# Removing the part along v: from three GpSimd products and a VectorE reduction per tile to eight fused VectorE operations

**Profile.** The page is one execution under the profiler, slowest core; times in us unless marked ns, Lnnn a source line. Parts: engine busy times, 40 slices in busy tenths (PEclk is TensorE's granted clock), DMA queues, the critical chain, the costliest instruction groups (busy, mean ns, idle before and its releaser), DMA issues.

```text
span 3792.7 us, 57812 instructions; the slowest of 8 cores (3767.8 to 3792.7 us)
## 1 busy us (share of the span) xinstructions
PE 3486.8 (92%) x18424; PEld 1680.4 (44%) x18424; DVE 2489.9 (66%) x3260; ACT 1228.3 (32%) x2310; POOL 1098.4 (29%) x1044
## 2 busy tenths in 40 slices
PE   6878788965799799999999999999999999999999
PEld 4545454544333244444444444444443444444444
DVE  5645545454234888888888888888885655555554
ACT  4478687855211123333333333333221000000000
POOL 2365656564444832222222222222221000000000
PEclk9999999978899899999999999999999999999999
DMA  6376776678443345555555555554336855885664
GB/s 158 101 193 212 213 207 198 205 188 233 157 145 107 116 122 163 157 158 161 167 167 165 157 162 167 165 156 147 99 110 216 284 180 188 267 293 188 194 192 142
DMA packets 181739, 663.60 MB, mean 175 GB/s; under 512 B 19664, under 2 KB 19984, under 8 KB 161472
## 3 DMA queue, kind: packets, MB, share of 16 engines
q1 hardware_dynamic: 172992, 637.61, 53.6%
q0 software_dynamic: 8448, 22.25, 3.7%
HBM read 605.95 MB, written 75.50 MB: 180 GB/s over the span
## 4 chain that ended last, share of the span: by engine, by line
PE 66%; DVE 9%; POOL 8%; issue 7%; DMA 6%; ACT 2%; DVEq 0%; POOLq 0%; ACTq 0%; SPq 0%
PE accps L1552 35%; PE accps L1876 21%; PE accps L767 4%; PE gps L641 3%; DMA xreg<-W_down 2%; DMA pw<-W_gate 2%; POOL xreg L1759 2%; POOL rab L1317 1%; POOL rab L1347 1%; POOL yb L1321 1%; DVE c L913 1%; DVE st L827 1%; DMA pw<-W_up 1%; DMA pw<-xb 1%; PE yps L739 1%
## 5 line engine op out<-in xcount | busy, mean ns | idle before, releaser
L1552 PE MATMUL accps<-slabB,slabA 128*128 128x512 bf16 x4096 | 931.1, 380 | 7.3 <-DVE slabA L1482 7.3
L1552 PEld LDWEIGHTS accps<-slabB,slabA 128*128 128x128 bf16 x4096 | 401.8, 98 | 496.0 <-issue 17.1
L1759 POOL TENSOR_TENSOR xreg<-slabA,xreg 128x512 bf16<-128x512 f32 x128 | 189.4, 1492 | 939.6 <-DVE xreg L1656 864.7
L1876 PE MATMUL accps<-slabB,xreg 128*128 128x512 bf16 x2048 | 448.2, 381 | 8.5 <-DVE xreg L1784 5.8
L641 PE MATMUL gps<-wq,slabA 128*128 128x512 bf16 (+1 forms) x2048 | 425.1, 334 | 27.5 <-DVE qb L887 22.7
L1876 PE MATMUL accps<-slabA,xreg 128*128 128x512 bf16 x2048 | 443.5, 379 | 1.0 <-DVE xreg L1784 1.0
L1552 PE MATMUL accps<-xreg,slabA 128*128 128x512 bf16 x1536 | 368.2, 383 | 23.4 <-DVE slabA L1656 11.6
L1472 DVE SCALAR_TENSOR_TENSOR slabA<-xreg,scl,slabA 128x1024 bf16<-128x1024 f32 x248 | 368.7, 1487 | 26.5 <-DVE slabA L1469 0.9
L1782 DVE TENSOR_SCALAR xreg<-xreg,scl 128x2048 bf16<-128x2048 f32 x128 | 165.6, 1294 | 331.3 <-PE accps L1876 233.9
L1552 PE MATMUL accps<-slabA 128*128 128x512 bf16 x1536 | 364.1, 380 | 18.1 <-ACT xreg L1627 13.3
L1175 ACT ACTIVATE pring<-sps 128x512 bf16<-128x512 f32 x508 | 297.8, 602 | 115.6 <-PE sps L707 112.7
(11 more groups left out here) (217 smaller groups left out, 4010.0 us busy)
## 6 DMA issues: line engine op xcount, KB each, us to landing
xreg<-W_down SPq DMA_DIRECT2D x128, 1024.0 KB, 6.1
pw<-W_up SPq DMA_DIRECT2D x128, 512.0 KB, 5.1
pw<-W_gate SPq DMA_DIRECT2D x128, 512.0 KB, 5.2
xreg<-W_down SPq DMA_DIRECT2D x128, 512.0 KB, 6.8
xreg<-W_up SPq DMA_DIRECT2D x124, 512.0 KB, 5.3
xreg<-W_gate SPq DMA_DIRECT2D x124, 512.0 KB, 5.1
hid_scr<-xreg SPq DMA_DIRECT2D x128, 256.0 KB, 7.5
slabB<-hid_scr SPq DMA_DIRECT2D x8, 2048.0 KB, 13.0
```

What stands on the lines that cost most here:

```text
L1552: mm = e.matmul(out, w[:, k * 128:(k + 1) * 128], a[:, k * 512:(k + 1) * 512], start=start and k == 0, stop=stop and k == 7, skip_group_ch ...
L1759: e.tensor_tensor(hst[q][row][:, half, :], silu[q][c], gout[c], ALU.mult).then_inc(S["hidden"], 1)
L1876: mm = e.matmul(bank(2 * dd + b), dtern[m % 3][:, k * 128:(k + 1) * 128], hslot[c][:, (16 * b + k) * 512:(16 * b + k + 1) * 512], start=(c ...
```

**Starting point.**

| | before |
|---|---|
| median of 3 runs | 3796.12 us (3790.42 to 3884.11) |
| profiled execution | 3794.28 us, span of its slowest core 3792.7 us |
| spans of the 8 cores | 3767.8 to 3792.7 us |
| TensorE busy | 3486.8 us, 92% |
| VectorE busy | 2489.9 us, 66% |
| GpSimd busy | 1098.4 us, 29% |
| ScalarE busy | 1228.3 us, 32% |

**Reference program.**

```python
attn = jax.nn.softmax(scores, axis=-1)
y = jnp.einsum('bkgts,bksd->bkgtd', attn, v)
...
norm = jnp.sqrt(jnp.sum(v_bt * v_bt, axis=-1, keepdims=True))
vn = (v_bt / jnp.maximum(norm, 1e-12))[:, :, :, None, :]
proj = jnp.sum(y_g * vn, axis=-1, keepdims=True) * vn
y_out = (y_g - proj).reshape(bsz, seqlen, dim)
out = y_out @ Wproj + y_out @ p_A @ p_B
```

**Patch.** A tile's part along v is taken off by VectorE alone: four operations that multiply by v and by the inverse square and accumulate the sum over the row, then four that multiply v by that sum and subtract. They are issued one slot after `start` or more, and the transposes four slots later still (six in the fourth group). GpSimd keeps the masks and the rotations. Two quantizations and a weight sum at the start of up and gate stand ahead of the last block's statistics instead of behind them.

```diff
@@ Slots.fill
+        def tile_go(n):
+            u = tiles.pop(0)[1]
+            if u % 4 in waiting:
+                y_turn(n, waiting[u % 4])
+            self.put("finish", n, u)
+            waiting[u % 4] = u
+            turns.append((n + (6 if n >= per * (HKV - 1) else 4), "y", u))
...
-            else:
-                tile_step(n, "finish") or tile_step(n, "product")
...
-            step = entry or tile_step(n, "reduce")
+            step = entry
+            if tiles and tiles[0][0] <= n and (not entry or tiles[0][0] < n - 1):
+                tile_go(n)
+                step = True
...
             for u in ends:
                 while len(tiles) >= 2:
-                    tile_go(n, tiles[0], True)
+                    tile_go(n)
                 self.put("start", n, u)
-                tiles.append([n + late(n, 1), "product", u])
+                tiles.append((n + 1, u))
@@ vector_attention
-            def reduce(u):
+            def finish(u):
+
                 c = c1[:, u % 2 * 4:u % 2 * 4 + 4]
-                e.wait_ge(S["product"], u + 1)
-                if u >= 2:
-                    e.wait_ge(S["finish"], 2 * (u - 2) + 1)
-                e.reduce_sum(c, tm, axis=AX.X).then_inc(S["reduce"], 1)
-                e.wait_ge(S["reduce"], 2 * u + 1)
-                e.tensor_scalar(c, c, wv[:, u % NV:u % NV + 1], -1.0, ALU.mult,
-                                ALU.mult).then_inc(S["reduce"], 1)
+                v = vf[:, u % NV, :]
+                e.wait_ge(S["start"], 2 * u + 2)
+                if u >= 4:
+                    e.wait_ge(S["y_turn"], u - 3)
+                for h in range(4):
+                    product = e.scalar_tensor_tensor(
+                        ybs[u % 4][:, h, :], t1s[u % 2][:, h, :], wv[:, u % NV:u % NV + 1], v,
+                        ALU.mult, ALU.mult, accum_out=c[:, h:h + 1])
+                product.then_inc(S["along"], 1)
+                e.wait_ge(S["along"], u + 1)
+                for h in range(4):
+                    last = e.scalar_tensor_tensor(ybs[u % 4][:, h, :], v, c[:, h:h + 1],
+                                                  t1s[u % 2][:, h, :], ALU.mult, ALU.subtract,
+                                                  reverse1=True)
+                last.then_inc(S["finish"], 1)
@@ gpsimd_attention
-            def finish(u, last):
...
-                e.tensor_tensor(tm, vb, c, ALU.mult).then_inc(S["finish"], 1)
...
-                e.tensor_tensor(ybs[u % 4], t1s[u % 2][:], tm, ALU.add).then_inc(S["finish"], 1)
...
-                for u in SL.get("product", n):
-                    vb = vf[:, u % NV, :].unsqueeze(1).to_broadcast([128, 4, 128])
-                    e.wait_ge(S["start"], 2 * u + 2)
-                    tm_free(e, last)
-                    e.tensor_tensor(tm, t1s[u % 2][:], vb, ALU.mult).then_inc(S["product"], 1)
@@ vector_up_gate
             weight_sum(e, 0, 4)
+            quantize(e, 4)
+            quantize(e, 5)
+            weight_sum(e, 1, 0)
             vector_stats(e, NB - 1)
-            quantize(e, 4)
+            quantize(e, 6)
             for r in range(4):
                 vector_apply_last(e, r)
-            quantize(e, 5)
-            weight_sum(e, 1, 0)
             empty(0, 0)
-            quantize(e, 6)
             weight_sum(e, 1, 1)
```

More of the change, by code:

```diff
@@ L43 @@
     NAMES = ("unit_out", "y_out", "unit_turn", "y_turn", "square_q", "square_k", "rms", "sums",
-             "scale", "rotate", "product", "reduce", "reduce_late", "finish", "finish_late",
-             "start", "abs_act", "abs_dve", "weigh")
+             "scale", "rotate", "finish", "start", "abs_act", "abs_dve", "weigh")
     def __init__(self):
@@ L175, in fill @@
             if entry:
-                reduce_before(n)
                 self.put("rotate", n, entry[2])
                 turns.append((n + 5, "unit", entry[2]))
-            else:
-                tile_step(n, "finish") or tile_step(n, "product")
             ends = []
@@ L247 @@
 SEMAPHORES = (
-    "abs_act", "abs_down", "abs_dve", "apply", "bm0", "bm1", "combo", "copied", "cs2", "cst",
[3 rows of a table removed]
[L252 to L256, removed]
[2 rows of a table removed]
+    "abs_act", "abs_down", "abs_dve", "along", "apply", "bm0", "bm1", "combo", "copied",
+    "cs2", "cst", "dl0", "dl1", "dl2", "down", "down_scale", "dquant", "dw0", "dw1", "dw2",
+    "evict", "exp", "finish", "flag", "gain", "gmax", "gv", "half", "hd0", "hd1", "hd2",
+    "hd3", "hd4", "hd5", "hd6", "hd7", "hidden", "hl0", "hl1", "hl2", "hl3", "hs0", "hs1",
+    "hs2", "hs3", "large_dve", "large_pe", "last_dve", "last_pool", "lowrank", "mask", "mm",
+    "msq", "ol0", "ol1", "ol2", "ol3", "ol4", "ol5", "os0", "os1", "os2", "os3", "os4", "os5",
+    "out", "pab", "padd", "pool_stat", "proj", "psq", "psum", "pw0", "pw1", "pw2", "quant",
+    "rms", "rotate", "scale", "scl", "scores", "set", "silu", "square", "start", "stat",
+    "sums", "total", "tots", "unit", "unit_out", "unit_turn", "value", "var", "wc0", "wc1",
[2 rows of a table added]
     "xnT_act", "xnT_dve", "xo0", "xo1", "xo2", "xo3", "xo4", "xrstd", "xs0", "xs1", "xshift",
@@ L361, in build_program @@
                   for i in range(2)]
-        tm = rab[:, 0:512].rearrange("p (h c) -> p h c", h=4)
         vf_h = sb("vf", [128, NV * 128], F32)
@@ L524, in after_attention @@
         def after_attention(e):
-            e.wait_ge(S["finish"], 2 * NU)
+            e.wait_ge(S["finish"], NU)
             e.wait_ge(S["rotate"], 3 * NU)
@@ L714, in tensor_attention @@
                     bank_wait(e, SL.turn_before["y", u])
-                    e.wait_ge(S["finish"], 2 * u + 2)
+                    e.wait_ge(S["finish"], u + 1)
                     for h in range(3):
@@ L952, in vector_attention @@
                     unit_scale(e, u)
-                for u in SL.get("reduce", n):
-                    reduce(u)
+                for u in SL.get("finish", n):
+                    finish(u)
                 for m in SL.get("abs_dve", n):
@@ L958, in vector_attention @@
                                     ALU.add, apply_absolute_value=True).then_inc(S["abs_dve"], 1)
-                for u in SL.get("reduce_late", n):
-                    reduce(u)
                 for u in SL.get("start", n):
@@ L967, in vector_attention @@
                     if u >= 2:
-                        e.wait_ge(S["finish"], 2 * (u - 2) + 2)
+                        e.wait_ge(S["finish"], u - 1)
                     e.tensor_tensor(t1s[u % 2][:].rearrange("p (b h) c -> p b h c", b=2),
@@ L1140, in unit_square_k @@
             if u >= NV:
-                e.wait_ge(S["finish"], 2 * (u - NV) + 1)
+                e.wait_ge(S["finish"], u - NV + 1)
             e.activation(vf[:, u % NV, :], G[:, bk * 512 + 128:bk * 512 + 256],
@@ L1272, in gpsimd_front, with unit_rotate @@
                 if k >= 2:
[L1273 to L1287, removed]
+                    unit_rotate(e, k - 2)
+        def unit_rotate(e, u):
             g, t, s = u // NT, TO[u % NT], u % 2
@@ L1292, in unit_rotate @@
             e.wait_ge(S["scale"], 4 * u + 2)
-            tm_free(e, last)
+            if u:
+                e.wait_ge(S["rotate"], 3 * u - 1)
             e.tensor_tensor(ra.rearrange("p h (a c) -> p h a c", a=2), q4, cb, ALU.mult)
@@ L1308, in gpsimd_attention @@
         def gpsimd_attention(e):
-            last = "rotate", NT - 1
-            def finish(u, last):
-                c = c1[:, u % 2 * 4:u % 2 * 4 + 4].unsqueeze(2).to_broadcast([128, 4, 128])
-                vb = vf[:, u % NV, :].unsqueeze(1).to_broadcast([128, 4, 128])
-                e.wait_ge(S["reduce"], 2 * u + 2)
-                if last[0] != "product" or last[1] > u:
-                    tm_free(e, last)
-                e.tensor_tensor(tm, vb, c, ALU.mult).then_inc(S["finish"], 1)
-                e.wait_ge(S["finish"], 2 * u + 1)
-                if u >= 4:
-                    e.wait_ge(S["y_turn"], u - 3)
-                e.tensor_tensor(ybs[u % 4], t1s[u % 2][:], tm, ALU.add).then_inc(S["finish"], 1)
             for n in range(SL.n_slots):
@@ L1337, in gpsimd_attention @@
                 for u in SL.get("rotate", n):
[L1338 to L1342, removed]
-                for u in SL.get("product", n):
-                    vb = vf[:, u % NV, :].unsqueeze(1).to_broadcast([128, 4, 128])
-                    e.wait_ge(S["start"], 2 * u + 2)
-                    tm_free(e, last)
-                    e.tensor_tensor(tm, t1s[u % 2][:], vb, ALU.mult).then_inc(S["product"], 1)
[L1348 to L1351, removed]
+                    unit_rotate(e, u)
                 if n == SL.per * (HKV - 1) + 2:
```

**Outcome.** New time over old: 0.9915, so faster.

The changed kernel took 3760.55 us (median of 6 runs), the kernel before 3793.81 us beside it: ratio 0.9915, 95% interval 0.9901 to 0.9928.

The account below looks back on a forecast made before the run. TensorE was taken to bound nearly the whole kernel, so the gain is what its waits lose: 3796 - 30 (transposes) - 3 (fourth group) - 4 (up and gate) = 3759 us, with 8 chances in 10 between 3732 and 3788 us.

Parts of the forecast that it names:

- TensorE loses 50.3 us in groups 1 to 3 at the transposes: Attention up to about 820 us: TensorE waits 30.2 + 20.1 us because GpSimd's last operation on the tile has not ended.
- about 60% of it, 30 us: First three groups of attention: 60% of the 50.3 us of transposes' waits counted as won, 30 us.
- removes the hand-overs to GpSimd and gives the transposes four slots: Finished tiles in attention: three GpSimd operations and a VectorE reduction between them go, and transposes get four slots.
- eight operations of 0.3 to 0.4 us: VectorE, each tile: eight operations over 128 elements, 2.4 to 3.2 us a tile, estimated from rows of 64 and 256 elements.
- the old reduction and its small scaling: VectorE's work replaced in each tile: a 0.68 us reduction and small scaling, making the change some 1.5 us more a tile.
- VectorE is about half busy: Attention: under 100 us added in all; part returns as waits for the division or a unit's scaling.
- The rival in the prediction: Short tiles at each group's start: VectorE late, 1.5 us at 64 tiles, nothing won, 3892 us; over 2% slower given 0.03.
- 3 us in the fourth group: Fourth group of attention, its end set by weight panels (44.4% of chain DMA): 3 us of the finishing operations' share won.
- 4 us at the start of up and gate: Quantizations moved ahead fill about 6 of VectorE's 8.8 idle us; one further delays the last block's normalisation; 4 us won.

**Why the prediction came out right, and which of its steps did not hold.**

The prediction was 3759 us (3732 to 3788); 3760.55 us was measured, ratio 0.9915 (0.9901 to 0.9928). The main cause of the gain is that TensorE no longer stands at the transposes of a finished tile until the tile's result is there (45.3 us before, 4.7 us after, in groups 1 to 3, mean of 8 cores), and for that it was enough to issue the transposes later. With their lead over the result raised from three slots to four in the kernel before, and the part along v left on GpSimd, the kernel took 3766.65 and 3770.39 us where the unchanged one took about 3805 (ratio 0.990), and its third group ended 33.8 us earlier; the whole change brought 30.3 us there.

What the 42 tiles from the 4th to the 46th transposes took, in us, mean of 8 cores, one trace each (the first and the third row are from one chip, the others from another). TensorE works off nearly the same products in all of them, and the cores whose traces have all their records agree within 3 us:

| | stretch | TensorE's waits | its busy time | granted clock |
|---|---|---|---|---|
| kernel before | 562.1 | 74.1 | 486.5 | 0.957 |
| before, with a lead of four slots | 530.4 | 51.7 | 476.8 | 0.975 |
| changed kernel | 533.6 | 58.4 | 473.7 | 0.976 |
| changed, old order at up and gate | 536.8 | 59.4 | 475.9 | 0.970 |
| changed, with a lead of three slots | 549.7 | 72.6 | 475.6 | 0.970 |
| changed, the four summing operations twice | 598.0 | 98.9 | 498.0 | 0.932 |
| changed, GpSimd busy as before | 617.6 | 116.5 | 500.2 | 0.922 |

- Said: TensorE loses 50.3 us in groups 1 to 3 at the transposes, and about 60% of it, 30 us, will be won, the rest coming back through VectorE's added work. The size held, 30.3 us, but not the way to it, so its closeness is in part luck. The waits at the transposes fell by about 90%, while TensorE's waits as a whole fell by only 15.7 us (74.1 to 58.4); the other 12.8 us of the stretch are its own products, at a granted clock of 0.976 instead of 0.957, which the prediction has no term for. And most of what came back was not VectorE's added work: with a lead of four slots alone, where VectorE got nothing more to do, all waits fell by only 22.4 us (to 51.7), since TensorE then met others, such as 6.9 us for the next weights (0.2 before). That the clock follows from the waiting is not shown by a run of its own; in these seven rows it is lowest where TensorE waits longest.
- Said: the change wins this because it removes the hand-overs to GpSimd and gives the transposes four slots. The second half alone suffices, the first half alone does not: with the move to VectorE and the lead of three slots kept, 31.0 us of the wait for the tile's result stayed and the kernel took 3778.94 and 3792.07 us (ratio 0.995). At three slots the move is worth 11.8 us at the end of group 3 (798.4 against 810.2 us, across two chips). At four it is worth nothing or costs a little: 784.9 against 776.4 us on the same chip. Counted from the division, the changed kernel's transposes even stand a little earlier than before, 5.8 slots behind it on average instead of 6.6, and 7.8 with the lead of four alone: VectorE's way to the result takes fewer slots, and part of the lead is made of these.
- The lead in the schedule is a least value. With four written in the kernel before, nine tiles whose waits had been the longest (2.5 to 3.8 us, 30.3 of the 50 us) were issued six slots behind, as the scheduler keeps transposes two slots apart; the waits that one slot more covered were the short ones. In the changed kernel these nine tiles have four slots, and no transposes of its groups 1 to 3 wait over 1.1 us for the result on the slowest core, so there the shorter way through VectorE may have helped. Which of the two it was for them was not run.
- Said: eight operations of 0.3 to 0.4 us, 2.4 to 3.2 us a tile, 1.5 us more than the old reduction and its small scaling. The operations took 0.34 to 0.35 us (median), and with accumulator reads of 0.08 us and collisions with GpSimd 2.75 us a tile. But the old work was mis-sized, at 0.68 us and a little: the scaling of four columns took 0.52 us on average, and the reduction stood 60.2 us at the head of VectorE's queue for GpSimd's product, so that the two held the queue 2.8 us a tile. Net, the queue is held 3.0 us a tile instead of 2.8 (it was 3.0 too with the lead of four slots alone).
- Said: VectorE is about half busy, so only part of the added time comes back. This step failed, and the error above hid it. With the four summing operations issued twice the queue was held 1.30 us a tile longer and the end of group 3 moved by 1.33 us a tile: all of it came back, and the kernel took 3858.5 us, ratio 1.0129. With 1.5 us a tile truly added, the forecast gain would have been a loss. The rival in the prediction, 1.5 us at each of 64 tiles, was the right mechanism at nearly the right rate; it did not act because there was almost nothing added. Of the 61.2 us by which the stretch in the table grew, 39.5 us are waits, and those that grew most are for VectorE's copies that free a bank (14.1 to 37.6 us), the tile's result (4.0 to 16.7) and the scaling of units (7.0 to 15.0), all of them work in the queue that was lengthened; the rest is TensorE's products, in a stretch where its clock fell from 0.970 to 0.932. Why VectorE's idle third did not take up the added work was not tested beyond this.
- Said: 3 us in the fourth group. Measured +0.8 us: DMA of weight panels is 35% of the chain there, and the fused operations took the place of GpSimd's.
- Said: 4 us at the start of up and gate, by filling 8.8 us of VectorE's idle time. With the old order put back the stage to the first product of down is 4.6 us longer, so the term held.
- Not in the sum: down was 3.6 us shorter (887.5 against 891.1 us), with the same program there. All kernels with the products on GpSimd show 891.1 to 893.5 us there and all with VectorE's operations 887.5 to 889.6, by one trace each. What makes this difference was not found. It makes up for the 3 us that the fourth group did not give.

That GpSimd's queue was relieved was not the cause: the kernels with the products left on GpSimd and a longer lead have the full gain. But that the fused operations run well beside GpSimd is due to the change having emptied it. With three operations of its old size a tile put back, whose result nobody used, the kernel took 3882.48 and 3884.12 us, because VectorE's operations stretched to a mean of 0.56 to 0.71 us.

**What to carry to other kernels.**

Before work is moved between engines, list the waits one by one and compare them with the distance in the consumer's program. Here 24 of 36 were shorter than a slot of 1.5 us, but the 12 longer ones were 36 of the 50 us, which the average of 1.4 us hides. Then try a longer lead alone, since it is one number in a schedule, and work out from the scheduler which slots each tile really gets. Cost an operation by the time its queue is held, the wait at its head included and overlaps counted once, not by its busy time; and do not call an engine's idle share slack until a doubled operation has shown that it is. Two changes in one (a move and a later issue) want a run of each alone, since the larger edit tends to get the credit. And compare TensorE's busy time for the same products along with its waits: of the 28.5 us won in the table's stretch, 12.8 us are in the busy time.

**What the runs showed of the hardware.**

VectorE's fused operations, with two tensors in SBUF, are held up by GpSimd's operations that read SBUF. One took 0.34 us alone and 1.11 us when it started 0.09 us after GpSimd's operation of 1.05 us, ending 0.15 us behind it. The order decides: all 86 that started while one of the added operations of GpSimd was running took 0.93 to 1.13 us; of 81 that had started ahead of one, the median was 0.34 us and GpSimd's took 1.16 us instead (median). In the changed kernel itself all 44 of them over 0.45 us, from 230 to 775 us on its slowest core, overlapped work on GpSimd, and the 246 that overlapped none took 0.35 us at most; the longest took 1.3 us there and 2.6 us over the whole run. VectorE's old reduction, with one tensor input, took 0.67 to 0.69 us in all of its 64 calls, 14 of which overlapped work on GpSimd. The Trainium skill, "SBUF — State Buffer", section "Who interferes with whom", states this as a rule: a VectorE instruction with two SBUF inputs contends with a GpSimd instruction that reads SBUF, and the order of issue decides which of the two is blocked. The traces agree, with the numbers above.

Few columns are no protection. The old scaling, over four columns, took 0.23 us in all 36 calls that overlapped nothing on GpSimd, and up to 1.33 us among the 28 that did.

An operation that also writes out its sum shows as two instructions on VectorE, the operation and an accumulator read of 0.08 us, which overlaps what comes behind it.
